# A two-layer decoder block on eight cores: the opening loads, the order of the cross attention's folds, and the placing of one weight split

## Chip, cores and metric

The kernel runs on the eight cores of one Trainium2 chip as one program. Each core gets its own slice of the data; there is no exchange between cores. The metric is the device time in microseconds of the slowest core.

## What is computed

The input x is (2, 512, 128). Two layers follow each other, each with self attention, cross attention on a context of 77 rows of 96, and a mixture of experts, and every block ends in a layer norm of the sum (post-norm):

```python
x = ln(x + L0_attn(x))      # attention over the batch of 2, 16 heads
x = ln(x + L0_xattn(x, ctx, mask))
x = ln(x + L0_ffn(x))       # shared + 8 experts, top 2, gelu, 512 wide
x = ln(x + L1_attn(x))      # delta rule, 4 heads, in chunks of 32
x = ln(x + L1_xattn(x, ctx))
x = ln(x + L1_ffn(x))       # shared + 8 experts, top 2, silu, 352 wide

# L0_xattn: 16 heads of 64, softmax over 77 keys
q = (ln(x)*gamma + beta) @ Wq; k, v = split(ctx @ Wkv)
out = concat_heads(softmax(mask(q @ k.T * 64**-0.5)) @ v) @ Wo + bo
```

## The kernel before

Every core computes one tile of 128 rows of the result, but carries all four tiles of its batch (HT = 4, rows turned so that the core's own tile is the last, OT = 3) through the first layer. Work is written out by hand for each engine: a block each for SyncE (all DMA issues), GpSimd, ScalarE, VectorE and TensorE, in program order, with semaphores between them. An instruction that waits holds everything behind it on its engine. `link` makes VectorE wait for its own last result.

**Opening.** SyncE issues the loads in the order of `LOADS`; `ident` and `cols` share one semaphore, so the first transposes wait for both. TensorE first runs W[0] matmuls on zeros (`keep_warm`), then turns z (`a_turn`, line 1492), and works through the self attention in two halves of 256 columns. `a_turn` of the second operand (arena) needs VectorE's normalization of the other batch (line 917) and a subtraction (line 1053).

**Ahead of the cross attention.** The projections are folded. `b_from_context(g, 0, ..)` makes keys and `b_from_context(g, XI, ..)` values from the context, eight heads each, 4 matmuls of 128x77 (line 1529); wxq is transposed (line 1542); the keys are then multiplied into Wq, 32 matmuls in four results (line 1551), which ScalarE evicts into b_z (line 600). ScalarE's evictions are counted by the semaphore b_fold, TensorE's results by b_fold_ps, and B_FOLD says which count each stands for. The values are multiplied into Wo by `b_out_values(g)`, g = 0, 1, 2 (line 1563), evicted at line 607; it waits until both groups of values are evicted (line 592). `norm_twice` makes res, the norm of pre, and z, the norm of that norm, from one set of means; both inverse roots are made by VectorE's Newton steps (`inv_sqrt`), and z is turned and evicted whole into xT.

**Units of the cross attention.** The 512 rows by 16 heads are cut into UNITS = 8 units: tile t = u // 2, half of the heads u % 2. Over i in range(11), with u = i - 3, each engine does:

- TensorE: `b_turn_unit(u)` (transposes of the probabilities, line 1593), `b_scores(i)` (mask and scores, lines 1582 and 1585), for odd u `b_project(u // 2)` (line 1636), and for i up to 3 `b_out_values(i - 1)`
- VectorE: copy of transposed probabilities (line 1118), max (line 1122), for units 1, 4 and 7 the subtraction of the max (line 1108), `split_c(e)` for the next block's weights (line 1095, `cw` low part), sum and reciprocal of unit i - 1 (lines 1130, 1131), then `b_add` and `stats` of finished tiles
- ScalarE: evictions of transposes (line 636), `b_exp(i - 1)` (eight of line 623, or one of line 619), `b_out_values` evictions, `high_c(i)` (line 537)
- GpSimd: `weigh(u)` multiplies the exponentials by the reciprocal sums (line 447); `root` makes an inverse root (line 441)

At i = 8 VectorE also does `split_c(5)`. After the loop it takes the means of three tiles, asks GpSimd for the root, normalizes them (line 917), adds the last tile (`b_add(OT)`, line 1100) and normalizes it. TensorE turns the three tiles and then the last (line 1663), and the experts' first block `c_hidden(0)` (line 1687) follows.

The experts' stage gelu output `hid` shares its memory with the first four stage buffers of `cw`; ScalarE waits for the sixth split ahead of it. SyncE waits for splits ahead of refilling the other buffers with `fw`.

Of the kernel before, what the change touches and what calls it, by code (L numbers as in the profile page):

```python
# [22 lines left out]
P = 128  # L23
# [32 lines left out]
B_FOLD = {"k": (1, 2), "qT": (3, 4), "vT": (5, 10), "z": (6, 7, 8, 9), "vo": (11, 12, 13)}  # L56
# [4 lines left out]
W = (17, 2, 4, 5, 3, 18, 4, 1, 19, 3, 3, 12, 8, 3, 17, 3, 0, 5, 2, 0, 3, 2, 4, 2, 2, 6)  # L61
# [32 lines left out]
def program(nc, a):  # L94
    ctx = ExitStack()
    with ctx:
# [161 lines left out]
        def s(name):  # L258
            if name not in sems:
# [5 lines left out]
                 ("ident", ident[:, :], a["ident"]),  # L265
                 ("wa", wa[:, :, :], a["wa"]),
                 ("cols", cols[:, :], a["cols"]),
# [42 lines left out]
        X, F, G, EX, H = range(5)  # L310
# [7 lines left out]

        NI = UNITS + LAG
# [109 lines left out]
        def _(pool):  # L429
# [21 lines left out]
            for at in range(2):  # L451
                root(HT, rt[:, 0, HT * at:HT * at + HT], rt[:, 2, HT * at:HT * at + HT])
            for u in range(UNITS - 1):
                weigh(u)
# [8 lines left out]
            root(HT, rt[:, 0, HT:2 * HT], rt[:, 2, HT:2 * HT])  # L463
            nc.gpsimd.memset(d_L, 0.0)
# [57 lines left out]
        def _(act):  # L522
# [52 lines left out]
            for g in range(2):  # L575
                act.wait_ge(s("b_fold_ps"), B_FOLD["k"][g])
                for k in range(2):
                    q = slice(XD * k, XD * k + XD)
                    ins = nc.scalar.activation(
                        b_kT[q, 4 * g:4 * g + 4, :],  # L580
                        ps[q, g, 0:4 * CTX].rearrange("p (c n) -> p c n", c=4), ACT.Copy)
                ins.then_inc(s("b_fold"), 1)
            for g in range(2):
                act.wait_ge(s("b_fold_ps"), B_FOLD["qT"][g])
                nc.scalar.activation(b_qT[:, 4 * g:4 * g + 4, :], ps[:, (2, 5)[g], :].rearrange("p (c n) -> p c n", c=4),
                                     ACT.Copy).then_inc(s("b_fold"), 1)
            def b_values(g):

                act.wait_ge(s("b_fold_ps"), B_FOLD["vT"][g])
                for k in range(2):  # L590
                    q = slice(XD * k, XD * k + XD)
                    ins = nc.scalar.activation(
                        b_vT.rearrange("p (c n) -> p c n", n=XZ)[q, 4 * g:4 * g + 4, CTX * k:CTX * k + CTX],
                        ps[q, (4, 7)[g], 0:4 * CTX].rearrange("p (c n) -> p c n", c=4), ACT.Copy)
                ins.then_inc(s("b_fold"), 1)
# [15 lines left out]
            b_values(0)  # L611
# [15 lines left out]
            turn(X, "x_g", "x_b")  # L627
            b_values(1)
            high_c(0)
            for i in range(NI):  # L630
                u = i - LAG
                t = u // 2
                if 0 <= u < UNITS:
                    for k0, k1 in ([(0, 4)] if u % 2 == 0 else [(8, XK)]):
                        act.wait_ge(s("b_turn_ps"), 3 * t + (1 if k0 == 0 else 3))
                        nc.scalar.activation(b_pT[:, k0:k1, :],
                                             ps[:, 4, 0:P * (k1 - k0)].rearrange("p (c n) -> p c n", n=P),
                                             ACT.Copy).then_inc(s("b_pT_act"), 1)
                if 1 <= i <= UNITS:
                    b_exp(i - 1)  # L640
                if 1 <= i <= 3:
                    b_out_values(i - 1)
                if 1 <= i < NE:
                    high_c(i)
# [13 lines left out]
            c_done(act, IN_B - 1)  # L658
# [189 lines left out]
        def _(dve):  # L848
# [83 lines left out]
            def norm_twice(src, dst, dst2, between=None):  # L932

                v, w, y = (rt[:, k, 0:2 * HT] for k in range(3))
                nc.vector.tensor_scalar(v[:, 0:HT], bn2[:, 0:HT, 1], EPS, None, ALU.add)
                link(nc.vector.tensor_scalar(v[:, HT:2 * HT], bn2[:, 0:HT, 1], 1.0 + EPS, EPS * EPS, ALU.mult, ALU.add))
                inv_sqrt(v, y, w)
                apply(src, dst2, y[:, HT:2 * HT], tell=True)
                if between:
                    between()  # L940
# [172 lines left out]
            for i in range(NI):  # L1113
# [18 lines left out]
                if i == UNITS:  # L1132
# [6 lines left out]
                    split_c(IN_B - 1)  # L1139
                if u >= 2 and u % 2 == 0:  # L1140
                    b_add(t - 1)
                if u >= 2 and u % 2 == 1:

                    dve.wait_ge(s("b_yadd"), t)
                    ins = stats(pre, t - 1, t)
            link(ins)
            means(0, OT)
            apply(pre, res, root(rt[:, 2, 0:OT], nc.vector.tensor_scalar(rt[:, 0, 0:OT], bn2[:, 0:OT, 1], EPS, None,
                                                                         ALU.add)), 0, OT, tell=True)
# [25 lines left out]

            need(dve, "tabs")
# [291 lines left out]
        def _(pe):  # L1468
# [68 lines left out]
            b_from_context(1, 0, 1)  # L1537
# [6 lines left out]
            b_from_context(0, XI, 4)  # L1544
            pe.wait_ge(s("a_yadd"), 2)
            for g in range(2):
                pe.wait_ge(s("b_fold"), B_FOLD["qT"][g])
# [18 lines left out]
            turn(X, z)  # L1566
            b_from_context(1, XI, 7)
            pe.wait_ge(s("xT_ready"), X + 1)

            def b_scores(u):  # L1570
# [4 lines left out]
                if u == 0:  # L1575
                    pe.wait_ge(s("b_mask"), 1)
                    pe.wait_ge(s("b_fold"), B_FOLD["z"][3])
                for b in range(2):
# [61 lines left out]
            b_scores(0)  # L1640
            need(pe, "wxo")
            for i in range(1, NI):
# [5 lines left out]
                if u >= 0 and u % 2 == 1:  # L1648
                    b_project(u // 2)
                if i <= 3:  # L1650
# [527 lines left out]
```

## Time and profile before

| | |
|---|---|
| three runs, median | 194.12 us (193.9 to 194.84) |
| the profiled execution | 194.11 us |
| its span on core 3, the slowest | 192.3 us |
| spans of the eight cores | 189.6 to 192.3 us |
| TensorE busy on core 3 | 175.8 us, 91% |
| VectorE | 142.6 us, 74% |
| ScalarE | 130.8 us, 68% |
| GpSimd | 53.8 us, 28% |
| chain that ended last | TensorE 54%, VectorE 24%, ScalarE 9%, issue 4%, DMA 3%, GpSimd 3% |

The span runs from the first to the last instruction of a core. Of TensorE's busy time 33.5 us are matmuls on zeros. The chain is followed back from the last instruction, at each step to what released it. Engines are named PE (TensorE), PEld (its weight loads), DVE (VectorE), ACT (ScalarE), POOL (GpSimd) and SPq (SyncE's DMA issues); PEclk is the granted clock as a share of 2.4 GHz. A timeline row merges neighbouring instructions of one kind and says in brackets how long the engine idled before them and what ended it.

### The profile page before, as it was taken

What the parts mean: (1) busy time and instruction counts of PE and PEld (TensorE: products, weight loads), DVE (VectorE), ACT (ScalarE), POOL (GpSimd) and SP (SyncE); (2) the same over time, 40 slices, a digit from 0 to 9 for tenths busy, and PEclk for the clock granted to TensorE, in tenths of its full rate; (3) what the DMA queues carried; (4) which work ended last, traced back from release to release, by engine and by line L of the source; (5) the groups of instructions that cost most, each with busy time, mean ns of one, the idle gap of its engine ahead of it and who ended that gap; (6) DMA issues with size and microseconds to landing.
All of it is one profiled execution on the core that took longest, in us unless ns stands there. A gap on an engine that the chain in (4) does not pass through costs nothing.

```text
span 192.3 us, 5393 instructions; the slowest of 8 cores (189.6 to 192.3 us)
## 1 busy us (share of the span) xinstructions
PE 175.8 (91%) x2194; PEld 129.2 (67%) x2194; DVE 142.6 (74%) x404; ACT 130.8 (68%) x280; POOL 53.8 (28%) x54
## 2 busy tenths in 40 slices
PE   7499999899897999999999998999999998899890
PEld 2268978687584577667777864675987544559790
DVE  2917989979896598999999998899422455448973
ACT  3054887996952999998999998676445863415550
POOL 6400002342422000000051003320899435023461
PEclk9969999999999999999999999999999999999999
DMA  4799999800412001204029410000000000000000
GB/s 129 185 266 397 288 272 336 199 14 0 123 31 95 0 0 28 100 3 123 3 53 354 143 68 0 3 5 0 3 7 3 3 0 3 0 0 3 2 5 15
DMA packets 7377, 15.69 MB, mean 82 GB/s; under 512 B 1955, under 2 KB 4235, under 8 KB 7256
## 3 DMA queue, kind: packets, MB, share of 16 engines
q1 hardware_dynamic: 7352, 15.35, 26.0%
q8 instruction: 17, 0.28, 0.6%
q14 instruction: 8, 0.07, 0.1%
HBM read 15.28 MB, written 0.07 MB: 80 GB/s over the span
## 4 chain that ended last, share of the span: by engine, by line
PE 54%; DVE 24%; ACT 9%; issue 4%; DMA 3%; POOL 3%; SPq 1%; POOLq 0%; DVEq 0%; ACTq 0%
PE ps L1687 11%; PE ps L1698 10%; PE ps L1814 5%; PE ps L1481 4%; DMA cols<-in_cols 3%; DVE cwf L1095 3%; PE ps L1498 3%; PE ps L1585 2%; PE ps L1636 2%; DVE sm L1122 2%; DVE sm L1130 2%; ACT arena L550 2%; DVE hid L1343 2%; PE ps L1891 2%; PE ps L2066 2%
## 5 line engine op out<-in xcount | busy, mean ns | idle before, releaser
L1481 PE MATMUL ps<-warm 128*128 128x512 f16 (+1 forms) x135 | 33.5, 388 | 1.2 <-DVE warm L1036 1.2
L441 POOL TENSOR_TENSOR rt<-rt,minus_half 128x1 f32<-128x1 f32 (+3 forms) x12 | 11.0, 914 | 71.1 <-DVE rt L1198 37.3
L1698 PEld LDWEIGHTS ps<-cwf,arena 128*128 128x128 f16 x432 | 24.8, 98 | 1.9
L1698 PE MATMUL ps<-cwf,arena 128*128 128x128 f16 x432 | 25.4, 219 | 0.0
L668 ACT ACTIVATE hid<-ps,fb 128x512 f32<-128x512 f32 x36 | 24.0, 690 | 1.9 <-PE ps L1687 1.7
L1182 DVE SCALAR_TENSOR_TENSOR arena<-hid,arena 128x512 f16<-128x512 f32 x36 | 23.2, 686 | 2.9 <-ACT arena L673 2.9
L1687 PE MATMUL ps<-arena,cwf 128*128 128x512 f16 x108 | 24.8, 379 | 0.0
L1481 PEld LDWEIGHTS ps<-warm 128*128 128x128 f16 x135 | 13.2, 102 | 13.8 <-issue 1.9
L673 ACT ACTIVATE arena<-hid 128x512 f16<-128x512 f32 x36 | 21.8, 637 | 0.0
L447 POOL TENSOR_TENSOR arena<-arena,sm 128x616 f32<-128x616 f32 (+1 forms) x8 | 9.5, 1188 | 37.2 <-DVE sm L1131 37.2
L1687 PEld LDWEIGHTS ps<-arena,cwf 128*128 128x128 f16 x108 | 10.3, 98 | 11.2 <-ACT arena L651 0.2
L503 POOL TENSOR_TENSOR arena<-arena 128x1152 f16<-128x1152 f32 x5 | 11.8, 2378 | 3.0 <-ACT arena L550 3.0
L2066 PE MATMUL ps<-hid,arena 128*128 128x128 f16 x162 | 10.5, 219 | 0.9 <-DVE hid L1449 0.9
L1172 DVE SCALAR_TENSOR_TENSOR pre<-ps,comb,pre 128x128 f32<-128x128 f32 x36 | 10.6, 343 | 0.4 <-PE ps L2080 0.2
L1636 PE MATMUL ps<-arena 128*128 128x128 f32 (+1 forms) x80 | 10.3, 277 | 0.4 <-DVE arena L1118 0.4
L1585 PE MATMUL ps<-arena,xT 128*128 128x308 f32 x32 | 10.6, 421 | 0.0
L1636 PEld LDWEIGHTS ps<-arena 128*128 128x128 f32 (+1 forms) x80 | 9.7, 191 | 1.3 <-DVE arena L1118 1.0
L2066 PEld LDWEIGHTS ps<-hid,arena 128*128 128x128 f16 x162 | 9.4, 98 | 1.5 <-DVE hid L1449 1.2
L543 ACT ACTIVATE arena<-arena 128x1152 f16<-128x1152 f32 x9 | 10.4, 1156 | 0.0
L1388 DVE TENSOR_TENSOR arena<-ps,arena 128x64 f32<-128x64 f32 x14 | 3.2, 225 | 8.8 <-PE ps L1891 8.8
L517 POOL TENSOR_TENSOR hid<-hid 128x384 f16<-128x384 f32 x8 | 7.2, 914 | 8.9 <-ACT hid L830 8.9
L623 ACT ACTIVATE arena<-ps,sm 128x77 f32<-128x77 f32 x40 | 9.3, 368 | 0.5 <-DVE sm L1122 0.5
(296 smaller groups left out, 363.4 us busy)
## 6 DMA issues: line engine op xcount, KB each, us to landing
arena<-in_fw SPq DMA_DIRECT2D x9, 576.0 KB, 3.8
arena<-in_cw SPq DMA_DIRECT2D x5, 512.0 KB, 19.4
hid<-in_cw SPq DMA_DIRECT2D x4, 512.0 KB, 10.4
wx<-in_wxkv SPq DMA_DIRECT2D x1, 768.0 KB, 9.2
tabs<-in_tabs SPq DMA_DIRECT2D x1, 764.0 KB, 18.7
wx<-in_wxq SPq DMA_DIRECT2D x1, 512.0 KB, 10.0
wx<-in_wxo SPq DMA_DIRECT2D x1, 512.0 KB, 9.4
rows<-in_rows SPq DMA_DIRECT2D x1, 452.0 KB, 16.1
```

Source lines behind the costliest of these rows:

```text
L441: nc.gpsimd.tensor_tensor(y, v, minus_half[0:rows, 0:1].to_broadcast([rows, n]), ALU.pow).then_inc(s("v_root"), 1)
L503: nc.gpsimd.tensor_tensor(fw[:, 1, e, :], f_stage[:, e % FSLOTS, :], fw[:, 0, e, :], ALU.subtract).then_inc(s("f_split_pool"), 1)
L668: nc.scalar.activation(hid[:, g % 2, c, :], ps[:, c, :], ACT.Gelu_apprx_tanh, bias=fb1[:, g, c:c + 1], scale=1.0 / (XS * WS)).then_inc(s(" ...
L673: nc.scalar.activation(hp[:, g % 2, 0, c - 1, :], hid[:, g % 2, c - 1, :], ACT.Copy, scale=HS).then_inc(s("c_high"), 1)
L1172: ins = nc.vector.scalar_tensor_tensor(pre[:, t, :], y, by, pre[:, t, :], ALU.mult, ALU.add)
L1182: nc.vector.scalar_tensor_tensor(hp[:, g % 2, 1, c, :], hid[:, g % 2, c, :], HS, hp[:, g % 2, 0, c, :], ALU.mult, ALU.subtract).then_inc(s ...
L1481: mm(ps[:, bank, at:at + w], warm[:, 0:128], warm[:, 0:w], start=start, stop=True, skip_group_check=not start)
L1585: ins = mm(ps[:, bank, 0:UC * CTX], xT[:, 128 * t:128 * t + 128], b_z[:, o:o + UC * CTX], start=False, stop=True, skip_group_check=True)
L1636: ins = mm(ps[:, Y_BANK[t], 0:128], b_pT[0:w, k, :], b_vo[0:w, k, :], start=(k == 0), stop=(k == XK - 1))
L1687: ins = mm(ps[:, c, :], cw[:, p, g, 128 * c:128 * c + 128], xs[:, q, :], start=(i == 0), stop=(i == 2))
L1698: ins = mm(out, hp[:, g % 2, p, c, 128 * t:128 * t + 128], cw[:, q, g, F0 + D * c:F0 + D * c + D], start=(first and i == 0), stop=(c == C0 ...
L2066: ins = mm(ps[:, 2 + 2 * (g % 2) + up, P * c:P * c + P], fw[:, p, g, o:o + P], f_xs[:, q, :], start=(i == 0 and c == 0), stop=(i == 2), sk ...
```

## The change

- W[0] goes from 17 to 21, and `cols` is issued ahead of `wa`.
- `norm_twice` sends the variance of z to GpSimd (`root`), makes res's root itself, and applies z between its first and its last Newton steps.
- TensorE transposes wxq ahead of the second keys. Both value groups move behind the first scores: the first behind `b_scores(0)`, the second behind `b_scores(1)`. ScalarE evicts both (`b_values`) behind exp(0); the three `b_out_values` evictions move one turn later.
- z is turned and evicted in halves, into two banks; scores of units 0 to 3 need only the first.
- VectorE's `split_c(5)` moves from i = 8 to a place behind the bias addition `pre = res + f_b2`, ahead of `gap`. ScalarE's wait ahead of the gelus goes to the fourth split. Means, variance and the request for the root of the first three tiles move to u = 6, ahead of the last copy.
- GpSimd's memset of d_L waits for the four z of the delta rule.
- Uses of `turned` and `xT_ready` are counted from 1, since X now counts twice.

```diff
-B_FOLD = {"k": (1, 2), "qT": (3, 4), "vT": (5, 10), "z": (6, 7, 8, 9), "vo": (11, 12, 13)}
+B_FOLD = {"k": (1, 4), "qT": (2, 3), "z": (5, 6, 7, 8), "vT": (9, 10), "vo": (11, 12, 13)}
-W = (17, 2, 4, ...
+W = (21, 2, 4, ...
+                 ("cols", cols[:, :], a["cols"]),
                  ("wa", wa[:, :, :], a["wa"]),
-                 ("cols", cols[:, :], a["cols"]),
...
-        X, F, G, EX, H = range(5)
+        X, F, G, EX, H = range(1, 6)
...
# GpSimd
+            root(HT, rt[:, 0, HT:2 * HT], rt[:, 2, HT:2 * HT])
             for u in range(UNITS - 1):
                 weigh(u)
...
+            pool.wait_ge(s("z_ready"), TILES_BEFORE[G] + HT)
             nc.gpsimd.memset(d_L, 0.0)
...
# ScalarE
+            b_keys_of(0)
             for g in range(2):
                 act.wait_ge(s("b_fold_ps"), B_FOLD["qT"][g])
...
+            b_keys_of(1)
...
-            b_values(0)
             for g in range(4):
                 b_keys(g)
...
-            turn(X, "x_g", "x_b")
-            b_values(1)
+            act.wait_ge(s("turned"), X)
+            nc.scalar.activation(xT[:, 0:2 * P], ps[:, X_HALF_BANK, 0:2 * P], ACT.Identity, scale=col("x_g"),
+                                 bias=col("x_b")).then_inc(s("xT_ready"), 1)
+            act.wait_ge(s("turned"), X + 1)
+            nc.scalar.activation(xT[:, 2 * P:S], ps[:, TURN_BANK[X], 0:2 * P], ACT.Identity, scale=col("x_g"),
+                                 bias=col("x_b")).then_inc(s("xT_ready"), 1)
             high_c(0)
...
+                if i == 4:
+                    b_out_values(2)
                 if 1 <= i <= UNITS:
                     b_exp(i - 1)
-                if 1 <= i <= 3:
-                    b_out_values(i - 1)
+                if i == 1:
+                    b_values(0)
+                    b_values(1)
+                if 2 <= i <= 3:
+                    b_out_values(i - 2)
...
-            c_done(act, IN_B - 1)
+            c_done(act, 3)
# VectorE, norm_twice
-                nc.vector.tensor_scalar(v[:, 0:HT], bn2[:, 0:HT, 1], EPS, None, ALU.add)
-                link(nc.vector.tensor_scalar(v[:, HT:2 * HT], bn2[:, 0:HT, 1], 1.0 + EPS, EPS * EPS, ALU.mult, ALU.add))
-                inv_sqrt(v, y, w)
-                apply(src, dst2, y[:, HT:2 * HT], tell=True)
-                if between:
-                    between()
+                def turned_set():
+                    dve.wait_ge(s("v_root"), roots[0])
+                    apply(src, dst2, y[:, HT:2 * HT], tell=True)
+                    if between:
+                        between()
+                nc.vector.tensor_scalar(v[:, HT:2 * HT], bn2[:, 0:HT, 1], 1.0 + EPS, EPS * EPS, ALU.mult, ALU.add).then_inc(
+                    s("v_ready"), 1)
+                roots[0] += 1
+                link(nc.vector.tensor_scalar(v[:, 0:HT], bn2[:, 0:HT, 1], EPS, None, ALU.add))
+                inv_sqrt(v[:, 0:HT], y[:, 0:HT], w[:, 0:HT], turned_set)
# VectorE, units
-                    split_c(IN_B - 1)
                 if u >= 2 and u % 2 == 0:
                     b_add(t - 1)
-                if u >= 2 and u % 2 == 1:
+                if u == UNITS - 2:
+                    dve.wait_ge(s("b_yadd"), OT)
+                    link(stats(pre, OT - 1, OT))
+                    means(0, OT)
+                    nc.vector.tensor_scalar(rt[:, 0, 0:OT], bn2[:, 0:OT, 1], EPS, None, ALU.add).then_inc(
+                        s("v_ready"), 1)
+                    roots[0] += 1
+                if u >= 2 and u % 2 == 1 and t < OT:
...
-            link(ins)
-            means(0, OT)
-            apply(pre, res, root(...), 0, OT, tell=True)
+            dve.wait_ge(s("v_root"), roots[0])
+            apply(pre, res, rt[:, 2, 0:OT], 0, OT, tell=True)
...
+            split_c(IN_B - 1)
             need(dve, "tabs")
             gap(6)
# TensorE
             a_project(1)
-            b_from_context(1, 0, 1)
             need(pe, "wxq")
             for g in range(2):
...
-            b_from_context(0, XI, 4)
+            b_from_context(1, 0, 1)
...
-                pe.wait_ge(s("b_fold"), B_FOLD["qT"][g])
+                pe.wait_ge(s("b_fold"), (B_FOLD["qT"][0], B_FOLD["k"][1])[g])
...
-            turn(X, z)
-            b_from_context(1, XI, 7)
-            pe.wait_ge(s("xT_ready"), X + 1)
+            for n in range(HT):
+                pe.wait_ge(s("z_ready"), TILES_BEFORE[X] + n + 1)
+                ins = nc.tensor.transpose(ps[:, (X_HALF_BANK, TURN_BANK[X])[n // 2], P * (n % 2):P * (n % 2) + P],
+                                          z[:, n, :], ident[:, :])
+                if n % 2 == 1:
+                    ins.then_inc(s("turned"), 1)
...
             b_scores(0)
+            b_from_context(0, XI, 4)
...
                     b_project(u // 2)
+                if i == 1:
+                    b_from_context(1, XI, 7)
                 if i <= 3:
                     b_out_values(i - 1)
```

## Rows read from the trace of the kernel before

**Rows 1.** Spans and mean granted TensorE clock of the cores.
```profile
core 0: 190.6 us, clock 0.997
...
core 3: 192.3 us, clock 0.990
...
core 6: 190.5 us, clock 0.998
```

**Rows 2.** Core 3 by stretches: busy us of engines, PEclk, DMA share, GB/s.
```profile
11.00:12.00 1.00, 1.00 (x4) 0.76 (x4) 0.00 (x0) 0.90 (x2) 0.00 (x0) 0.50 1.08 254
```

**Rows 3.** Timeline of core 3, TensorE: start us, us, engine, what, [idle before].
```profile
1.19 5.21 PE L1481 MATMUL ps<-warm 128*128 128x512 f16 x17 [1.19 <-DVE warm L1036]
...
9.04 0.66 PE L1492 MATMUL ps<-ident,z 128*128 128x128 f32 x4 [2.65 <-DMA cols<-in_cols]
...
25.45 0.31 PE L1582 MATMUL ps<-mask_b,ident_b 128*128 128x308 bf16 x1
```

**Rows 4.** The same for core 0.
```profile
8.96 0.66 PE L1492 MATMUL ps<-ident,z 128*128 128x128 f32 x4 [1.98 <-DMA cols<-in_cols]
...
23.68 0.31 PE L1582 MATMUL ps<-mask_b,ident_b 128*128 128x308 bf16 x1
```

**Rows 5.** DMA issues of core 3: KB each, us to landing.
```profile
wa<-in_wa SPq DMA_DIRECT2D x1, 256.0 KB, 5.5
...
cols<-in_cols SPq DMA_DIRECT2D x1, 4.5 KB, 6.2
```

**Rows 6.** Timeline of core 6, opening.
```profile
9.58 0.60 DVE L917 TENSOR_SCALAR arena<-arena,bn,rt 128x128 f32<-128x128 f32 x2
...
10.76 0.44 PE L1492 MATMUL ps<-ident,arena 128*128 128x128 f32 x2
```

**Rows 7.** Timeline of core 3, ahead of the cross attention.
```profile
5.68 1.03 POOL L441 TENSOR_TENSOR rt<-rt,minus_half 128x4 f32<-128x4 f32 x1 [2.01 <-DVE rt L1041]
...
20.86 0.17 DVE L935 TENSOR_SCALAR rt<-bn 128x4 f32<-128x4 f32 x1
...
22.17 0.85 ACT L592 ACTIVATE arena<-ps 64x308 f32<-64x308 f32 x2
...
22.75 1.11 DVE L917 TENSOR_SCALAR z<-pre,bn,rt 128x128 f32<-128x128 f32 x4
23.09 1.64 ACT L600 ACTIVATE arena<-ps 128x308 f32<-128x308 f32 x4
```

**Rows 8.** Chain that ended last, in order of time: start us, us, what.
```profile
21.16 0.85 PE ps L1529 x8
22.01 1.99 PE ps L1551 x32
```

**Rows 9.** Timeline of core 3, first units of the cross attention.
```profile
27.03 0.80 DVE L1122 TENSOR_REDUCE sm<-ps 128x8 f32<-128x616 f32 x1 [0.78 <-PE ps L1585]
...
27.75 1.22 DVE L1095 SCALAR_TENSOR_TENSOR cwf<-hid,cwf 128x1024 f16<-128x1024 f32 x1
...
27.87 1.84 ACT L623 ACTIVATE arena<-ps,sm 128x77 f32<-128x77 f32 x8 [0.50 <-DVE sm L1122]
...
31.08 1.72 PE L1563 MATMUL ps<-wx,arena 128*128 128x128 f32 x14
...
31.37 0.75 DVE L1122 TENSOR_REDUCE sm<-ps 128x8 f32<-128x616 f32 x1
...
32.03 1.79 DVE L1095 SCALAR_TENSOR_TENSOR cwf<-hid,cwf 128x1024 f16<-128x1024 f32 x1
...
42.30 0.80 DVE L1122 TENSOR_REDUCE sm<-ps 128x8 f32<-128x616 f32 x1 [1.18 <-PE ps L1585]
```

**Rows 10.** Timeline of core 3, last units of the cross attention.
```profile
54.14 1.72 DVE L1095 SCALAR_TENSOR_TENSOR cwf<-arena,cwf 128x1024 f16<-128x1024 f32 x1
...
55.86 2.65 PE L1636 MATMUL ps<-arena 128*128 128x128 f32 x20
...
58.57 0.86 DVE L917 TENSOR_SCALAR res<-pre,bn,rt 128x128 f32<-128x128 f32 x3 [0.96 <-POOL rt L441]
```

More of the change, by code:

```diff
@@ L55 @@
 XZ = XW + 2 * CTX - P
-B_FOLD = {"k": (1, 2), "qT": (3, 4), "vT": (5, 10), "z": (6, 7, 8, 9), "vo": (11, 12, 13)}
+B_FOLD = {"k": (1, 4), "qT": (2, 3), "z": (5, 6, 7, 8), "vT": (9, 10), "vo": (11, 12, 13)}
 KQ = HT + 1
 KB = GH * GK + GH
-W = (17, 2, 4, 5, 3, 18, 4, 1, 19, 3, 3, 12, 8, 3, 17, 3, 0, 5, 2, 0, 3, 2, 4, 2, 2, 6)
+W = (21, 2, 4, 5, 3, 18, 4, 1, 19, 3, 3, 12, 8, 3, 17, 3, 0, 5, 2, 0, 3, 2, 4, 2, 2, 6)
 XS, WS, HS = 2.0 ** 10, 2.0 ** 6, 2.0 ** 4
@@ L315, in program @@
         OWN_BANK = 5
+        X_HALF_BANK = 5
         NI = UNITS + LAG
@@ L574, in _, with b_keys_of @@
             act.wait_ge(s("b_zero"), 1)
-            for g in range(2):
+            def b_keys_of(g):
                 act.wait_ge(s("b_fold_ps"), B_FOLD["k"][g])
@@ L1138, in _ @@
                                             ALU.mult).then_inc(s("b_prob_dve"), 1)
-                    split_c(IN_B - 1)
                 if u >= 2 and u % 2 == 0:
                     b_add(t - 1)
-                if u >= 2 and u % 2 == 1:
-                    dve.wait_ge(s("b_yadd"), t)
-                    ins = stats(pre, t - 1, t)
-            link(ins)
-            means(0, OT)
-            apply(pre, res, root(rt[:, 2, 0:OT], nc.vector.tensor_scalar(rt[:, 0, 0:OT], bn2[:, 0:OT, 1], EPS, None,
-                                                                         ALU.add)), 0, OT, tell=True)
+                if u == UNITS - 2:
[6 more added lines that the diff above has]
+                if u >= 2 and u % 2 == 1 and t < OT:
+                    dve.wait_ge(s("b_yadd"), t)
+                    stats(pre, t - 1, t)
+            dve.wait_ge(s("v_root"), roots[0])
+            apply(pre, res, rt[:, 2, 0:OT], 0, OT, tell=True)
             b_add(OT)
@@ L1577, in b_scores @@
                     pe.wait_ge(s("b_fold"), B_FOLD["z"][3])
+                    pe.wait_ge(s("xT_ready"), X)
+                if u == 4:
+                    pe.wait_ge(s("xT_ready"), X + 1)
                 for b in range(2):
```

## Prediction

> **What bounds the kernel now.** I read the spans and granted clocks of the cores first. All eight do the same work, the time is that of the slowest, and the slowest is core 3 with 192.3 us; core 6 has 190.5 and core 0 has 190.6 [rows 1]. The profiled execution took 194.11 us, 1.8 us more than its span, and the median is 194.12, so the sum below can be made against either.
>
> Then I asked what core 3 lost, with the busy time and clock by stretches: from about 11 us to 14 us its TensorE was granted 0.50, the 1.2 GHz level [rows 2]; core 0 had no such stretch there. The two timelines price this. Core 3 goes from its first transpose (9.04) to its first scores (25.45) in 16.41 us [rows 3], core 0 from 8.96 to 23.68 in 14.72 us [rows 4]. The drop costs 1.69 us, and 192.3 - 190.6 = 1.7 us: all of core 3's excess. Ahead of the drop its TensorE idled for 2.65 us until `cols` landed [rows 3]; core 0's shorter idle, 1.98 us, was followed by no drop [rows 4].
>
> Last I read the timeline of the cross attention in order of issue. There VectorE is nearly always busy (max, sum, split of the next stage's weights), with 1.18 us of idle at the sixth max [rows 9]. So a hold-up of the scores by more than a few tenths is paid in full.
>
> **Opening: W[0] from 17 to 21, `cols` ahead of `wa`.** Transposes wait for `ident` and `cols` together. `wa` lands 5.5 us after its issue and `cols` 6.2 us after its own, 0.47 us later issued, that is about 1.2 us behind `wa` [rows 5] (6.2 + 0.47 - 5.5). Moved ahead, `cols` should land 0.5 (its issue alone) to 1.2 us sooner; I take 0.8. Four more matmuls, at 5.21/17 = 0.31 us or less each [rows 3], lengthen the warm-up by 0.9 us, so the idle of 2.65 us shrinks to about 1.0, well under core 0's 1.98. Core 3 then starts near 8.2, keeps its clock, and ends at 192.3 - 1.69 - 0.8 = 189.8. Cores 0 and 2 start alike and come to about 190.0. But core 6 gains nothing: its second-half transposes at 10.76 follow VectorE, whose last normalization of the other batch starts at 9.58 and takes 0.60, plus the 0.42 subtraction that follows it, not `cols` [rows 6]. It stays at 190.5. So the slowest core goes from 192.3 to 190.5: -1.8 us. Bounds: -0.8 if some core still falls to 1.2 GHz, -2.3 if the late cores gain on every path. `wa` lands half a microsecond later, and is wanted about 1.2 us after the start, behind the eviction; it hides there.
>
> **Norm by GpSimd.** `norm_twice` now sends one variance to GpSimd ahead of its own Newton steps. Before, the variance is ready at 20.86 and z starts at 22.75 [rows 7]. GpSimd took 1.03 us for four such roots in the opening [rows 7], and with the two hand-overs z starts near 22.25, 0.5 us sooner; if both engines slowed each other it would be nothing, at best it is 0.6. The three last Newton steps (0.2 us each) now follow the masks, so VectorE is free for the first max at 26.25 - 0.5 + 0.6 = 26.35; it was free at 27.03 - 0.78 = 26.25 [rows 9].
>
> **Folds in another order, x by halves.** TensorE's blocks follow each other without a gap: the value fold of 8 matmuls from 21.16 (0.85), then the key fold's 32 from 22.01 (1.99) [rows 8]. On ScalarE the eviction of those values (0.85) lies ahead of the four b_z evictions (1.64) and of xT [rows 7]. Now the values are gone from both, and wxq is transposed ahead of the second keys. The second keys end at 21.16 and are evicted by 22.1, in time for the key fold's second half, which runs 21.16 to 23.15 as a whole. ScalarE ends b_z near 24.04, and the first half of xT, which is all that the first scores need, near 24.5. The first scores start at 24.55 instead of 25.45: 0.9 us on TensorE. They take 1.58 us to the max (25.45 to 27.03), giving 26.13; VectorE is free later, at 26.35. First max: 27.03 to 26.35, -0.7 us.
>
> **What those values cost later.** ScalarE does exp(0) from 27.2 to 29.0 (1.84 us [rows 9]), then b_values(0) and b_values(1), 2 x 0.88 = 1.75 with the hand-over (0.85 in [rows 7]), to 30.8. `b_out_values` waits on TensorE for both, and b_out_values(0) stands in the queue ahead of b_scores(2). TensorE, done with the moved value folds at 28.9, idles 1.9 us to 30.85; the 14 matmuls take 1.72 [rows 9], b_scores(2) starts at 32.55, and its max, 1.5 us on, at 34.1 where it was at 31.37: +2.7. Behind the max wait split_c(1), the sum and reciprocal of unit 1, and so GpSimd's weighing and the transposes. I carried each engine's queue on in this way. Max 3 comes 2.8 us later than before, at 37.6, and max 4 2.5 later, at 41.1. ScalarE's last value eviction, 40.9, then holds b_project(0), which had started with the scores' end, by 0.7 us; that block (2.4) and b_scores(5) follow, and max 5 is at 45.2 instead of 42.30. Net +2.9 us, after the 0.7 won in front. From there the queues are as before. Bounds: +2.2 if the projection's hold-up is hidden, +3.4 if every new wait adds.
>
> One row speaks for a smaller loss: split_c(1) took 1.79 us beside GpSimd's weighing, where the same form takes 1.22 alone [rows 9]. Now it starts at 34.8, behind the weighing that ends near 32.1, and costs 1.22; the next one likewise. I have used the short times in the walk, 0.57 us for each. The Trainium skill (GPSIMD Engine Reference, Specifications) says that GpSimd shares its SBUF interfaces with VectorE and contends with instructions that have two SBUF inputs; the row agrees. With the long times the loop would cost some +3.7.
>
> **End of the loop.** split_c(5), 1.72 us at 54.14, leaves the queue ahead of the last rows; the inverse root is asked for one unit earlier and hides behind the copy of the last transposes. The three normalized tiles, now from 58.57, would be ready by 57.7, ahead of the last projection, which ends at 58.51 [rows 10]. The transposes that had to wait for the tiles now follow the projection. The last b_add, which stood behind the three tiles (to 59.43), comes near 58.4, but `low_x` waits for ScalarE's copy of the first transposes, and the last tile starts about 0.85 us sooner. -0.85 us (bounds -0.6 and -1.0). split_c(5) itself now lies between the bias addition and `gap`, in VectorE's idle time ahead of the router's logits: nothing; uncovered it would cost 1.22. SyncE's second `fw` load waits for this split and issues some 8 us later; its user comes more than 15 us behind: nothing.
>
> **The GpSimd memset of d_L** moves behind the z of the delta stage. It ran beside that z and no longer does, but the eviction after it starts when ScalarE finishes its own weight scaling, the last to end. Nothing (at most -0.2).
>
> **Sum.** 194.1 - 1.8 (opening) + 2.9 (loop, front included) - 0.85 (end) = 194.35; I say 194.3 us, no change.
>
> **Rivals.** *Slower, by the clock*: TensorE now idles 1.9 us inside the loop with fp32 bursts around it. That is just under core 0's 1.98 us, without a drop, and well under core 3's 2.65, with one. If a core falls to 1.2 GHz there, the opening's price of 1.69 us is paid again in a stretch where TensorE sets the pace: 194.3 + 1.7 = 196.0. It decides as soon as one of the eight does. Against it: the equal idle of core 0 passed. The Trainium skill (TensorE: Matmul & The Clock Gate, "The HAM clock gate") has TensorE fall back to 1.2 GHz after an idle stretch and return after a busy one; core 3 shows both. *Slower, by the loads*: `cols` lands no sooner for the slowest core or another keeps a late start; the opening gives 1.0 instead of 1.8: 195.1. *Faster*: VectorE and ScalarE make up more of the wait (loop +2.0, as the first bound with a still earlier first max), or the late cores start sooner still (-2.3): 192.9 to 193.2. For it: the front, the opening and the end are gains in themselves, and only the wait on values speaks against. *The change does nothing in the loop*, were the values evicted before TensorE asks, can be left out: 1.75 us of ScalarE work stand in its queue behind exp(0).
>
> **Chances and range.** Forecast 0.42; clock rival 0.16; loads rival 0.12; faster 0.30. What a measurement tells from no change is 0.5%, 0.97 us: 193.15 to 195.1. Of the forecast's cases nearly all lie inside; so same 0.43, faster 0.29, slower 0.28. The likeliest case's own range is 193.5 to 195.1; with the rivals I take 192.6 to 195.9.
>
> **What would show it.** Opening: no core under 0.998, first transposes between 7.9 and 8.4, idle ahead of them at most 1.2. Front: first scores 0.9 us nearer to the first transposes, first max 0.7. Loop: TensorE idle of 1.9 us ahead of the first b_out_values, max 2 about 34.1 minus the opening's shift, VectorE idle over 3 us before it. End: the three tiles normalized before the last projection ends. I am wrong if that idle is under 1 us, or if a core shows 0.50 within the loop, or if the slowest core is late for a reason that lies in none of these stretches.

## The result, and the profile after

The changed kernel takes 196.12 us, median of 20 runs (194.32 to 197.84), beside 194.75 us for the kernel before on the same chip (20 runs, 193.62 to 195.98). The ratio is 1.0062, its 95% interval 1.0041 to 1.0083. On three further chips the ratio was 1.0105 (1.0064 to 1.0146), 1.0101 (1.0059 to 1.0144) and, with two loads in the old order, 1.0103 (1.0052 to 1.0154). So the change makes the kernel slower by 0.6 to 1%, and the prediction of 194.3 us (192.6 to 195.9) was wrong: its range ends just below the measured time. Part of that miss is the base: the three runs that gave 194.12 us are the first of these 20, whose median lies 0.63 us higher. Against its own base the forecast was +0.2 us; measured are +1.2 (1.0062) here and +2.0 on the three further chips. Medians are over all runs; ratios, and the means of spans below, leave out the disturbed ones.

The profiled execution took 196.03 us. Spans and granted clocks of its cores:
```profile
core 0: 192.2 us, clock 0.982
core 1: 192.6 us, clock 0.982
core 2: 191.7 us, clock 0.981
core 3: 192.2 us, clock 0.982
core 4: 192.6 us, clock 0.986
core 5: 194.2 us, clock 0.983
core 6: 192.6 us, clock 0.986
core 7: 191.8 us, clock 0.979
```
Before, the slowest core alone was under 0.995 [rows 1]; now all are. I read the slowest, core 5, in time order. The opening and the front first, on TensorE (start us, us, engine, what, idle before in brackets):
```profile
1.19 6.69 PE L1508 MATMUL ps<-warm 128*128 128x512 f16 x21 [1.19 <-DVE warm L1057]
7.71 0.99 PE L1519 MATMUL ps<-ident,z 128*128 128x128 f32 x4
...
22.19 0.29 PE L1614 MATMUL ps<-mask_b,ident_b 128*128 128x308 bf16 x1 [0.79 <-ACT xT L634]
...
25.64 1.01 PE L1556 MATMUL ps<-ctxT,wx 96*128 96x77 f32 x8
28.27 2.60 PE L1589 MATMUL ps<-wx,arena 128*128 128x128 f32 x14 [1.61 <-ACT arena L599]
30.66 0.47 PE L1614 MATMUL ps<-mask_b,ident_b 128*128 128x308 bf16 x1
30.92 1.23 PE L1617 MATMUL ps<-arena,xT 128*128 128x308 f32 x2
```
The transposes no longer wait [rows 3, 4], and the first scores start at 22.19. Then the wait of the forecast: the 14 matmuls of `b_out_values(0)` (L1589) stand idle for 1.61 us until ScalarE's eviction of the values (L599), and the third scores (L1614, L1617) stand behind them. But the block takes 2.60 us here. On core 0 the same block takes 1.83, behind the same idle:
```profile
28.33 1.83 PE L1589 MATMUL ps<-wx,arena 128*128 128x128 f32 x14 [1.60 <-ACT arena L599]
30.00 0.30 PE L1614 MATMUL ps<-mask_b,ident_b 128*128 128x308 bf16 x1
30.14 0.68 PE L1617 MATMUL ps<-arena,xT 128*128 128x308 f32 x2
```
The stretches of core 5 name the difference (length of the stretch; busy time of PE, PEld, DVE, ACT, POOL; then the granted clock, the DMA share and GB/s):
```profile
28.00:29.00 1.00, 0.73 (x6) 0.73 (x7) 0.38 (x2) 0.97 (x2) 0.50 (x1) 1.00 0.97 320
29.00:30.00 1.00, 1.00 (x7) 1.00 (x7) 0.00 (x0) 0.91 (x2) 0.71 (x1) 0.57 1.00 297
30.00:31.00 1.00, 1.00 (x7) 0.94 (x6) 0.00 (x0) 0.09 (x1) 0.00 (x0) 0.50 1.06 324
31.00:32.00 1.00, 1.00 (x4) 0.46 (x4) 0.00 (x0) 1.00 (x2) 0.00 (x0) 0.50 0.90 315
32.00:33.00 1.00, 1.00 (x5) 0.83 (x4) 0.00 (x0) 0.45 (x1) 0.00 (x0) 0.73 0.97 344
```
The second of these, 0.57 in the mean, holds 0.13 us at full clock and the rest at 0.50: from about 29.1 us, 0.9 us after the matmuls had resumed, TensorE was granted 0.50, the 1.2 GHz level, until about 32.5. Cores 4 to 7 show this, cores 0 to 3 do not. ScalarE and VectorE show where the wait starts and what it holds up, with rows of the end below them:
```profile
24.80 1.83 ACT L629 ACTIVATE arena<-ps,sm 128x77 f32<-128x77 f32 x8 [1.34 <-DVE sm L1143]
26.46 1.76 ACT L599 ACTIVATE arena<-ps 64x308 f32<-64x308 f32 x4
```
```profile
23.96 0.80 DVE L1143 TENSOR_REDUCE sm<-ps 128x8 f32<-128x616 f32 x1
...
33.10 0.80 DVE L1143 TENSOR_REDUCE sm<-ps 128x8 f32<-128x616 f32 x1 [4.68 <-PE ps L1617]
33.81 1.22 DVE L1116 SCALAR_TENSOR_TENSOR cwf<-hid,cwf 128x1024 f16<-128x1024 f32 x1
...
43.72 0.80 DVE L1143 TENSOR_REDUCE sm<-ps 128x8 f32<-128x616 f32 x1 [1.40 <-PE ps L1617]
...
58.05 0.86 DVE L932 TENSOR_SCALAR res<-pre,bn,rt 128x128 f32<-128x128 f32 x3 [0.37 <-POOL rt L442]
...
63.41 1.23 DVE L1116 SCALAR_TENSOR_TENSOR cwf<-arena,cwf 128x1024 f16<-128x1024 f32 x1
64.97 0.19 DVE L1015 TENSOR_TENSOR sm<-ps,rows 128x32 f32<-128x32 f32 x1 [0.34 <-PE ps L1691]
```
Four evictions, 1.76 us together, stand behind the exponentials of 1.83. VectorE waits 4.68 us for the third scores; before, the third max followed without a wait [rows 9]. On core 0, whose clock stayed up, the wait is 3.02 us:
```profile
24.02 0.80 DVE L1143 TENSOR_REDUCE sm<-ps 128x8 f32<-128x616 f32 x1
...
31.51 0.80 DVE L1143 TENSOR_REDUCE sm<-ps 128x8 f32<-128x616 f32 x1 [3.02 <-PE ps L1617]
```

The starts of such marks, subtracted on each core, give the account (us; before is core 3's timeline with core 0's opening; where cores differ, the two groups):

| stretch | before | changed | difference |
|---|---|---|---|
| first transposes to first scores | 14.72 | 13.81 to 14.48 | -0.9 to -0.2 |
| first scores to first max | 1.58 | 1.77 | +0.2 |
| first to third max | 4.33 | 7.49; 9.14 with the clock down | +3.16; +4.81 |
| third to sixth max | 10.93 | 10.63 | -0.30 |
| sixth to eighth max | 7.07 | 7.07 | 0 |
| eighth max to the experts' first matmul | 12.87 | 11.83 | -1.04 |
| from there to the delta stage's Gram matmuls | 59.37 | 59.6 to 60.7 | +0.3 to +1.3 |

The last row is seen on this chip alone: core 0 shows a granted clock of 0.81 from about 102 to 117 us, cores 4 to 7 for some 6 us, and in all 20 runs of the changed kernel here cores 0 to 3 have a mean clock of 0.964 to 0.985. In the two later profiles of the same kernel, on other chips, this stretch takes 59.37 us on every core and no core shows 0.81. But the profile of the kernel before, taken with the first of its runs on this chip, does not show it either (mean clocks 0.990 to 1.000). So neither the chip alone nor the change alone explains it, and it stays open.

### The profile page after: what moved, and what is told of

Its sections match the earlier page's. It is cut to its first block, busy times and chain, and to the rows that moved or that the text cites. A ratio compares the mean times of both kernels' runs of the same rounds, so it can differ in the third digit from the quotient of the medians.

```text
span 194.2 us, 5406 instructions; the slowest of 8 cores (191.7 to 194.2 us)
## 1 busy us (share of the span) xinstructions
PE 177.9 (92%) x2198; PEld 130.2 (67%) x2198; DVE 141.2 (73%) x404; ACT 131.0 (67%) x281; POOL 55.0 (28%) x55
## 4 chain that ended last, share of the span: by engine, by line
PE 53%; DVE 24%; ACT 10%; issue 5%; POOL 4%; DMA 2%; POOLq 0%; SPq 0%; DVEq 0%; ACTq 0%
PE ps L1722 11%; PE ps L1733 10%; PE ps L1849 5%; PE ps L1508 4%; PE ps L1668 4%; DMA arena<-in_x_oth 2%; POOL rt L442 2%; PE ps L1617 2%; ACT arena L553 2%; DVE hid L1370 2%; DVE cwf L1116 2%; PE ps L2101 2%; ACT arena L546 2%; PE ps L1926 2%; DVE sm L1143 2%
## 5 line engine op out<-in xcount | busy, mean ns | idle before, releaser
L1508 PE MATMUL ps<-warm 128*128 128x512 f16 (+1 forms) x139 | 34.5, 390 | 1.2 <-DVE warm L1057 1.2
L442 POOL TENSOR_TENSOR rt<-rt,minus_half 128x1 f32<-128x1 f32 (+3 forms) x13 | 12.0, 922 | 82.3 <-DVE rt L1225 37.3
L1722 PE MATMUL ps<-arena,cwf 128*128 128x512 f16 x108 | 25.4, 385 | 0.0
L1508 PEld LDWEIGHTS ps<-warm 128*128 128x128 f16 x139 | 13.7, 103 | 14.7 <-issue 2.7
L1143 DVE TENSOR_REDUCE sm<-ps 128x8 f32<-128x616 f32 x8 | 6.4, 797 | 7.1 <-PE ps L1617 7.0
L1617 PE MATMUL ps<-arena,xT 128*128 128x308 f32 x32 | 11.4, 445 | 0.0
```

What stands on the lines that cost most here:

```text
L442: nc.gpsimd.tensor_tensor(y, v, minus_half[0:rows, 0:1].to_broadcast([rows, n]), ALU.pow).then_inc(s("v_root"), 1)
L1508: mm(ps[:, bank, at:at + w], warm[:, 0:128], warm[:, 0:w], start=start, stop=True, skip_group_check=not start)
L1617: ins = mm(ps[:, bank, 0:UC * CTX], xT[:, 128 * t:128 * t + 128], b_z[:, o:o + UC * CTX], start=False, stop=True, skip_group_check=True)
L1722: ins = mm(ps[:, c, :], cw[:, p, g, 128 * c:128 * c + 128], xs[:, q, :], start=(i == 0), stop=(i == 2))
```

## The experiments

Each kernel ran beside the kernel before on its chip. "Changed" is the changed kernel, and times between marks are those of the table. The kernels of c1, of c2, of c3 and of c4 each shared a chip.

**The parts one at a time.** The opening alone is the kernel before with
```
-W = (17, 2, 4, ...
+W = (21, 2, 4, ...
-("wa", ...), ("cols", ...),
+("cols", ...), ("wa", ...),
```
and the end alone is the kernel before with the sixth split moved and the root asked for early (cut to its three main lines):
```
-                    split_c(IN_B - 1)     # VectorE, unit 7
+                if u == UNITS - 2:        # stats, means, v_ready
+            split_c(IN_B - 1)             # ahead of gap(6)
```


> The changed kernel once more, beside the others on one chip. Theory A (idle and clock): the loop stall of TensorE lets several cores fall to the 1.2 GHz level; first max to third max takes 7.5 us on cores that keep the clock and 9.1 us on those that do not, and the whole is 0.6% slower, +1.2 us on the median. Rival B (the experts' stage): the 0.81 clock in the experts' stage, seen on all cores of the changed kernel's profile and on none of the one before, comes with the change and is the larger part; then it shows again here and the kernel before does not have it on the same chip. Rival C: 0.81 is the chip's own and comes in both.

> The kernel before with W[0] at 21 and cols ahead of wa, nothing else. Theory A: no core falls to 1.2 GHz in the opening, slowest core 1.5 to 1.8 us shorter where the kernel before has such a core, about -0.5 us where it has none; median -0.5 to -1.5 us. Rival B predicts the same, with no 0.81 in the experts' stage unless the kernel before has it too. Were the opening worth nothing, the first transposes would start no sooner than 8.9 us on the slowest core.

> The kernel before with the sixth split moved behind the bias addition and the root of the three tiles asked for at unit 6, nothing else. Eighth max to the first experts' matmul 11.8 us instead of 12.87 (-1.04), median -1.0 us. If the split cost something in its new place, the stage from the first experts' matmul to the gram matmuls would be longer than 59.37 us at full clock.

Measured: changed again 195.34 us, ratio 1.0105 (1.0064 to 1.0146); opening alone 193.39, ratio 1.0006 (0.9985 to 1.0028); end alone 192.73, ratio 0.9975 (0.9951 to 0.9998). The end gives what the table says: eighth max to experts 11.83 instead of 12.87, and the mean over runs of the middle core's span falls from 190.46 to 189.44. In the time of the slowest core half of that arrives, 0.5 us by the ratio (0 to 0.9), where 1.0 was expected. Its split costs nothing in the new place: the experts' stage stays at 59.37. The opening alone moves its transposes 0.65 us ahead of those of the end alone (mean start 7.84 to 8.49), but the first scores only 0.45 (22.84 to 23.29), and the time not at all, where 0.5 to 1.5 us less were expected. The middle core's span does not fall either, 190.66 in the mean beside 190.46. In the one profile of the opening alone the six cores without a later fall take 130.1 to 131.4 us from the experts' first matmul to their end, those of the kernel before 130.1 to 130.6. Why is open.

The changed kernel again shows 0.50 in the loop, now on cores 1, 4 and 5 (first to third max 9.14), and none on the five others (7.49).

**The idle filled.** Seven warm-up matmuls behind the second value fold:
```
                 if i == 1:
                     b_from_context(1, XI, 7)
+                    keep_warm(7, 5)
```


> The changed kernel with seven matmuls on zeros (about 1.5 us) in TensorE's idle time ahead of the first b_out_values; nothing of the wait is taken away. Theory A: no core shows 0.50 in the loop, first max to third max is 7.5 us on all cores, and the slowest core is up to 1.65 us shorter: median -0.7 to -1.2 us against the changed kernel. If the fall does not matter (the slowest core is slow for 0.81 in the experts' stage), the median stays within 0.3 us of the changed kernel.

> The changed kernel with seven matmuls on zeros in the idle time, once more. Theory A: no core falls in the loop; if the falls set the slowest core's time the median is 0.5 to 1.2 us under the changed kernel's on this chip. Rival (the first measurement was right: falls elsewhere, in the opening and the delta stage, set the slowest core as often): within 0.4 us of it.

TensorE on core 5 in the second of these runs:
```profile
25.88 1.01 PE L1556 MATMUL ps<-ctxT,wx 96*128 96x77 f32 x8
26.73 1.68 PE L1508 MATMUL ps<-warm 128*128 128x512 f16 x7
28.50 1.83 PE L1589 MATMUL ps<-wx,arena 128*128 128x128 f32 x14
```
In both profiles, 16 cores, none falls in the loop, and first to third max is 7.49 on all. In the four profiles with the idle left (the three of the changed kernel and c4 below) 13 of 32 cores fall there. So the idle brings the fall, and each fall costs 9.14 - 7.49 = 1.65 us. But the times are 195.15 us, ratio 1.0084 (1.0057 to 1.011), and 196.29, ratio 1.0086 (1.0049 to 1.0123): these ratios are 0.2 and 0.15% under those of the changed kernel on the same chips, well inside the intervals, where 1.65 us would be 0.85%. Both expectations of 0.5 us or more at the median missed. In both profiles other stretches made the slowest core. In the first it was core 0 with 193.5 us, which had waited 1.61 us for the load `wa` in the opening. In the second it was core 7 with 195.1 us, at the delta stage:
```profile
123.00:124.00 1.00, 0.55 (x2) 0.46 (x2) 0.94 (x2) 0.86 (x3) 1.00 (x1) 0.60 0.00 0
124.00:125.00 1.00, 1.00 (x4) 0.81 (x3) 0.89 (x5) 0.12 (x1) 1.00 (x1) 0.50 0.00 0
125.00:126.00 1.00, 1.00 (x4) 0.69 (x3) 0.90 (x5) 0.00 (x0) 0.49 (x2) 0.50 0.09 25
...
130.00:131.00 1.00, 1.00 (x6) 0.64 (x5) 0.96 (x3) 0.79 (x3) 0.00 (x0) 0.51 0.00 0
```
Such falls, past 120 us, are on three and four cores of the two filled runs, on three and two of the changed kernel's (c1, c3), and also on two of the opening alone and one of the root alone: no single part of the change is needed for them. Whether filling makes more of them is not told apart by so few.

**The queue undone in two ways.** First TensorE's order: the products behind the scores they held up.
```
-                if i <= 3:
-                    b_out_values(i - 1)
+                if i == 2:
+                    b_out_values(0)
+                if i == 3:
+                    b_out_values(1)
+                    b_out_values(2)
```
Then the folds and evictions of the values where they were, all else of the change kept (cut; the lines that leave the loop are not shown):
```
-B_FOLD = {"k": (1, 4), "qT": (2, 3), "z": (5, 6, 7, 8), "vT": (9, 10), ...
+B_FOLD = {"k": (1, 4), "qT": (2, 3), "vT": (5, 10), "z": (6, 7, 8, 9), ...
+            b_values(0)                   # ScalarE, ahead of the keys
+            b_values(1)                   # ScalarE, behind xT
+            b_from_context(0, XI, 4)      # TensorE, ahead of the q fold
+            b_from_context(1, XI, 7)      # TensorE, ahead of b_scores(0)
```


> The changed kernel with b_out_values one turn later on TensorE (0 behind b_scores(2), 1 and 2 behind b_scores(3)), so that the third scores no longer wait for the values. Theory A (the values' wait is the loop's whole loss): first max to third max back to 4.3 to 4.6 us on all cores, no core at 0.50 in the loop, the spans 2.5 to 3 us shorter than the changed kernel's, ratio to the kernel before 0.985 to 0.995. Rival (ScalarE's extra 1.75 us ahead of exp(1) sets the pace whatever TensorE does): first max to third max improves, but third to sixth max grows by 2 us or more, and the median stays within 1 us of the changed kernel's.

> The changed kernel with the value folds and their evictions where they were before (first ahead of the key fold, second ahead of the scores), all else as changed: one part undone. Theory A: first max to third max 4.33 us, third to sixth 10.93, eighth max to experts 11.83; first transposes to first scores 14.0 to 14.5; the median 1.0 to 1.8 us under the kernel before. If the other parts were the loss, it would stay slower than the kernel before.

> The version with the value folds and evictions where they were, again beside the changed kernel. Theory A: ratio to the kernel before 0.990 to 0.995, 2.5 to 3.5 us under the changed kernel. If the first result was luck of the chip, it would lie at 0.998 or above.

> The changed kernel as a measure for the other three on the same chip. Theory A (queue wait 1.05 us net from first transposes to first experts' matmul, plus 1.65 us on each core whose clock falls at the wait): ratio to the kernel before 1.006 to 1.011; some cores at 9.1 us from first to third max, none at another value than 7.5 or 9.1. Theory C (0.81 is the chip's own): the experts' stage again 59.37 us.

VectorE on core 0 with the products behind:
```profile
23.32 0.80 DVE L1143 TENSOR_REDUCE sm<-ps 128x8 f32<-128x616 f32 x1
...
27.70 0.75 DVE L1143 TENSOR_REDUCE sm<-ps 128x8 f32<-128x616 f32 x1
28.71 1.45 DVE L1116 SCALAR_TENSOR_TENSOR cwf<-hid,cwf 128x1024 f16<-128x1024 f32 x1 [0.27 <-ACT cwf L540]
```
The same with the values back:
```profile
24.13 0.80 DVE L1140 TENSOR_REDUCE sm<-ps 128x8 f32<-128x616 f32 x1 [0.61 <-PE ps L1617]
...
28.46 0.75 DVE L1140 TENSOR_REDUCE sm<-ps 128x8 f32<-128x616 f32 x1
29.12 1.80 DVE L1113 SCALAR_TENSOR_TENSOR cwf<-hid,cwf 128x1024 f16<-128x1024 f32 x1
```
First to third max is 4.38 and 4.33 us, with no idle of 1.6 us ahead of the products and no fall in the loop on any core of either. Products behind: 192.62 us, ratio 0.9915 (0.9882 to 0.9947). Values back: 192.45, ratio 0.9909 (0.9873 to 0.9944), and on the next chip 192.00, ratio 0.9889 (0.9853 to 0.9925), beside the changed kernel's 195.86 and 1.0101 there. That is 3.9 us between two kernels that differ in the values alone. The account of the marks gives -3.16 (third max) +0.30 +0.7 (first scores later, 22.26 to 22.97 in the mean of the cores) -0.2 (scores to first max) = -2.4 us on a core without a fall, and 1.65 more on one with it: -4.0. The middle core's span, mean over runs, is 2.7 us shorter (191.81 to 189.13), near the first of these; that the 3.9 meets the second rests on the slowest core being one that fell, which the filled runs above do not bear out. The front is not what was expected: with the values back, cores without a fall take 14.6 to 15.7 us from first transposes to first scores, against 14.72 before and an expected 14.0 to 14.5.

With the products behind, the third to the sixth max takes 11.87 instead of 10.93, so from the transposes to the sixth max it needs 31.8 us at the least, where the kernel before needs 31.6: the front's 0.9 us is gone again. The rival of its expectation named this growth, at 2 us or more; it is 0.9.

**The eviction split, and the root alone.** `b_values(0)` ahead of the first exponentials, in the changed kernel (c2) and with the products behind as well (c3); and the kernel before with only the z of `norm_twice` by GpSimd.
```
+                if i == 1:
+                    b_values(0)
                 if 1 <= i <= UNITS:
                     b_exp(i - 1)
                 if i == 1:
-                    b_values(0)
                     b_values(1)
```


> The changed kernel with the first values evicted ahead of exp(0), in ScalarE's idle time there (1.34 us); the second stay behind exp(0). Theory A: exp(0) starts some 0.45 us later, TensorE's wait ahead of the first b_out_values shrinks from 1.6 to about 1.2 us, first max to third max 7.5 to about 7.05 us, and no or fewer cores at 0.50. Rival (the wait does not decide): no change in that interval.

> The changed kernel with the products one turn later on TensorE and the first values evicted in ScalarE's idle time ahead of exp(0). In the version with the products behind alone, third to sixth max took 11.88 us (10.93 before), because exp(1) and what follows stood behind 1.75 us of evictions and the products behind each other. Theory A: first max 0.3 us later, first to third max 4.4, third to sixth 11.3 to 11.6; ratio 0.988 to 0.993, level with or up to 0.3 us under the version with the values back. If TensorE's own order of products sets the 11.88, it stays there and nothing is won.

> The kernel before with norm_twice's z by GpSimd's root, nothing else. The folds and ScalarE set the first scores there, so: z starts 0.5 us sooner, first transposes to first scores stays 14.72 (at most -0.1), first max as before or 0.1 us later since VectorE has three Newton steps behind the masks; median within 0.3 us of the kernel before.

The first: 194.55 us, ratio 0.9998 (0.9959 to 1.0036); first to third max 7.24, idle ahead of the products 1.36, one core of eight down to 0.50 in the loop. The wait shrinks by 0.25 us, where 0.4 was expected, and yet the ratio is 1% under the changed kernel's on other chips; the changed kernel did not run on this one, so how much of that is the chip is open. The second: 193.24, ratio 0.996 (0.9932 to 0.9988), third max 4.88 behind the first. That misses its expectation (4.4, and 0.988 to 0.993), and nothing is won over the products behind alone. The root alone: 193.79, ratio 0.9995 (0.9957 to 1.0033), and the first max is where it was: TensorE sets it, and an earlier z alone does not move TensorE. Two of its cores idled longer ahead of the first transposes than core 3 did before [rows 3], and were granted 1.0 from there on. TensorE on core 6:
```profile
9.39 0.66 PE L1498 MATMUL ps<-ident,z 128*128 128x128 f32 x4 [2.79 <-DMA cols<-in_cols]
9.88 0.59 PE L1487 MATMUL ps<-warm 128*128 128x512 f16 x2
```

**The order of the loads.** The traces so far showed a wait that the prediction had costed at nothing. Core 1 of the values back (c2):
```profile
8.67 0.66 PE L1516 MATMUL ps<-ident,z 128*128 128x128 f32 x4 [1.46 <-DVE z L929]
9.16 0.59 PE L1505 MATMUL ps<-warm 128*128 128x512 f16 x2
10.88 1.22 PE L1522 MATMUL ps<-xT,wa 128*128 128x256 f32 x2 [1.13 <-DMA wa<-in_wa]
```
The first projection waits for `wa`, now behind `cols`, and the core was at 0.50 from 11 to 14 us. Three more kernels, each with 21 warm-up matmuls: the values back again, the same with `wa` first, and the changed kernel with `wa` first.
```
-("cols", ...), ("wa", ...),
+("wa", ...), ("cols", ...),
```


> The changed kernel with the value folds and evictions where they were, a third time, as the mark for the next run. Both theories: a ratio near 0.99 to the kernel before; cores that wait for wa ahead of the first projection in one or two of eight.

> The same with the two loads in the old order (wa ahead of cols; still 21 warm-up matmuls). Theory A, the order of the loads is a gain taken back: no core waits for wa (in the 24 openings profiled so far with the old order none waited 0.3 us or more, in 80 with the new one 11 did, up to 2.34), all wait 0.3 to 1.5 us for cols again, and the median is the same as or up to 0.3% under that of the run beside it. Theory B, cols ahead of wa is worth the 0.5 to 1.2 us that the prediction gave it: the first scores come 0.5 us later on the slowest core, and the ratio is 0.3% or more above.

> The changed kernel with the two loads in the old order and nothing else. Theory A: the same ratio as the changed kernel had, 1.010, or up to 0.3% less, with the fall to 1.2 GHz in the loop still on three or four cores. Theory B: 1.013 or more.

Measured: 192.09 us, ratio 0.9882 (0.9839 to 0.9926); 192.73, ratio 0.9917 (0.9883 to 0.9951); 196.48, ratio 1.0103 (1.0052 to 1.0154). With `wa` first no core of any profile (40 cores) waits 0.3 us or more for it, with `cols` first 12 of 96 do (the 80 of the expectation should have been 88). With the values back and `wa` first, the first scores come 0.45 us later in the mean (23.47 to 23.02, the fallen core left out), transposes wait up to 2.05 us for `cols`, and one core fell in the opening behind 1.86 us. The ratio is 0.35% above the one beside it. That is theory B at its own price, but the two intervals overlap, and in the changed kernel theory A's 1.010 came out. So `cols` first is worth at most some tenths of a per cent, and theory A, that it takes a gain back, is not borne out. The changed kernel with `wa` first fell in the loop on two cores; three or four were expected.

## Why the prediction was wrong, step by step

**The wait in the loop: right in place and chain, its sum too high.** TensorE idles ahead of `b_out_values(0)` behind exp(0) and the evictions, and the scores behind it are late; two ways of taking this away brought the third max back. The idle is 1.61 us, not 1.9. The third max comes 3.16 us later behind the first, 3.4 were forecast. The sixth was to be 2.9 us late against the kernel before, all included; it is 14.72 to 13.81, +0.18, +3.16, -0.30, together 2.1. The forecast 0.7 us by which the last value eviction would hold `b_project(0)` did not come: on core 0 that block starts at 37.86, behind scores of 37.23 + 0.68. That is the first of the bounds (+2.2). split_c(1) ran in 1.22 us behind the weighing, as taken (beside it 1.45 and 1.80, in the two kernels above).

**The front: right on the cores that start last.** First scores 0.9 us nearer on the cores that start last; where a core starts early, the front gives only 0.2 to 0.4. The first max follows by 0.2 more, as worked out.

**The end: right.** -1.04 for a forecast -0.85; the three tiles start at 58.05 on core 5, ahead of the end of the last projection (57.28 + 2.40). The sixth split, the second `fw` load and the memset cost nothing that shows.

**The clock, a step that failed.** I held an idle of 1.9 us to be passed because core 0 had passed 1.98, and gave the rival 0.16. In four profiles two to four of eight cores fell behind an idle of 1.6. An idle's length does not sort them: core 6 above passed 2.79 us, and core 1 fell behind 1.46 and 1.13, with two warm-up matmuls between. The Trainium skill (TensorE: Matmul & The Clock Gate, "The HAM clock gate") says that the chip's look at TensorE's activity runs on by itself and does not start with the kernel; cores of one profile with the same idle and a different outcome are in keeping with that, but do not show it. A chance per core of 13 in 32, taken as independent, makes at least one fall among eight cores near certain, and each of the four profiles had two or more. The rival's price on a core was right, 1.65 us (1.69 forecast). That its 196.0 us is also what was measured is luck: with the loop's sum at +2.1 instead of +2.9 it would give 195.2, the base was 0.63 us higher, and the opening's 1.8 us did not come. Its "it decides as soon as one of the eight does" is not borne out: with the falls filled away the time fell by 0.2%, within the noise.

**The opening, the step that failed by most.** It is the term -1.8 us of the sum, and measured alone it is nothing: 1.0006 of before, -0.3 to +0.5 us by its interval. Transposes start 0.65 us sooner and the first scores 0.45. I took "the slowest core" from one profiled execution, whose excess of 1.7 us was one fall in the opening. In the mean over runs the slowest core of the kernel before lies 1.16 us above the middle one, and with the opening alone still 1.04: nearly all of the excess is made elsewhere. The falls past 120 us in its profile are one such place; the rest is not traced. And "`wa` hides there" was wrong: 12 of 96 cores waited for it.

**The sum.** For a core without falls the runs give +2.1 (loop and front) - 1.04 (end) = +1.1 us, and the middle core of the changed kernel is 1.27 and 0.85 us longer than before (c1, c3; mean over runs). The slowest is 2.0 longer in both, 0.9 over the +1.1, where a fall is 1.65. How much of that 0.9 the loop's falls own is not settled: with them filled away the slowest core stayed at 193.28 and 193.99, for 193.60 and 194.17. The forecast's own sum with the three measured terms is 194.1 + 0 (opening) + 2.1 - 1.04 = 195.2, or 195.8 from the base of 194.75; 196.12 was measured. So most of the miss is the opening's 1.8 us, lessened by a loop that cost 0.8 less. Also open is the 0.81 clock of the first chip.

**The version that beats both** is the changed kernel with the values back: 192.45, 192.00 and 192.09 us on three chips, ratios 0.9909, 0.9889 and 0.9882.

## What to carry to other kernels

An operand that is produced later must be asked for later too: whatever stands in an in-order queue behind its user pays the wait, here 3.2 us at a third max for 0.9 us won in front. Do the move and reorder the user together, or leave both. And when a program runs on eight cores, a wait on TensorE is not proved harmless by one core that passed a like one: price it as wait plus fall, with the chance that any of the cores falls, and fill the idle once to see whether the fall reaches the slowest core's time (here it did not measurably); do not count as a gain the repair of one fall seen in one execution.

## What the runs showed that I had not expected

- The same idle of 1.6 us, at the same place of the program, was followed by 1.2 GHz on 13 of 32 cores. The level came 0.2 to 1.3 us after matmuls had resumed (core 5 of the first profile: resumed 28.27, lowered near 29.13), so the lost time lies in the block behind the wait and in the scores behind it.
- Seven warm-up matmuls in that idle kept all 16 cores at full clock there, and the kernel was no measurably faster.
- With a 4.5 KB load moved ahead of one of 256 KB, an eighth of the cores waited for the large one, by up to 2.34 us; in the old order none of 40 waited 0.3 us.
- On one chip the granted clock of the changed kernel stood at 0.81 for some 15 us in the experts' stage, neither of the two levels seen elsewhere; the kernel before there and 15 later profiles do not show it.
